# A gated recurrence on one core: the order of its products, a scan for the low parts, a moved sigmoid and 13 copies of the state

## The chip, the cores and the metric

The kernel runs on one core of one Trainium2 chip. The metric is the device time of the execution in microseconds. Three runs of the kernel before gave 1773.31, 1771.50 and 1773.34 us, median 1773.31.

## The reference

Two sequences of 1024 tokens with 256 features pass through two layers, each with a residual. Layer 0 is a modulated linear map and a feed-forward network whose operands are quantised to a 4-bit grid in blocks of 16. Layer 1 is a recurrence over the 1024 tokens and a mixture of 32 experts of 64 hidden units, of which each token takes the one with the largest router logit. What orders the work is the recurrence:

```
gates = xp_t + h @ Wr                    # h: 2 x 256, Wr: 256 x 768
f, o, g = split(gates, 3)
sf = sigmoid(f)
c_new = c * sf + (1 - sf) * tanh(g)
h_new = sigmoid(o) * tanh(c_new)
```

Step t + 1 needs h_new of step t in every one of its products, so the 1024 steps can only follow one another.

## The kernel before

**Staging.** The tokens are cut into 16 chunks (`c`) of 64 steps (`s`, a "place"), with both sequences side by side: one chunk is 128 token rows, one step has 2 columns. The features lie on the 128 partitions in two halves (`k` for the contracted half, `m` for the produced half). While chunk c runs through its recurrence, the engines also work on layer 0 of chunk c + 1 and on the experts of chunk c - 1. This background is written out by hand: a list of places says which piece (a product, a reduction, a copy) stands behind which step on each engine (`background`, `layer_one`, `layer_two`, `layer_two_rest`, `layer_two_last` on TensorE; `background` on ScalarE and VectorE). Every engine runs its own list in order and waits on semaphores. `idle` puts products on TensorE that nobody reads (512 columns each): two per step in chunk 0 at places without a piece of layer 0, two per step in chunk 15 at places where layer 0 has ended. In chunk 1 the second-layer products at places 2 to 9 are missing, since they belong to chunk c - 2 (`layer_two_rest`); from chunk 2 on there are three in each of those steps. Places 10, 11 and 12 carry no, two small and six small products.

**A step on TensorE** (`recurrent`, L345 to L384). h and Wr are each kept as a high and a low fp16 part, scaled by 16 and 32; three of the four products of parts are summed (high x high, low weight x high state, high weight x low state). A product loads a 128 x 128 block of weights and moves a 2-column state, repeated 16 times by a stride of zero, so 32 columns; the 16 sums lie side by side in the bank `gates`, and only the first is read. The seeds (the x part of the gates) are copied into the bank four steps at a time (`seed_gf`, `seed_o`). There are 24 products for g and f, 8 waiting for half 0 of the high state, 8 for half 1 and 8 for the low state, and then 12 for o. `gf_done` counts a half of f and g that is complete: half 0 after the 20th product, half 1 after the 24th. `o_done` follows the 36th. g's weights are doubled, so one sigmoid serves both: tanh(g) = 2 sigmoid(2g) - 1.

**A step on ScalarE** (`gate_functions`, L630): a sigmoid of f and g for each half into `fold` (L636, waits for `gf_done`), o's sigmoid into `so` (L640, waits for `o_done`), tanh of the cell for each half into `tc` (L644, waits for the cell), the copy of an earlier state into the history (L669), then the background.

**A step on VectorE** (`cell`, L867): a scan for each half that turns `fold` into the new cell (L875), at every fourth step a seed of f and g (L859), the high part of h for each half (L884, fp16 of 16 x so x tc), the whole h in fp32 (L885), a copy of the kept value for the next scan (L887), the low part of both halves as fp32 h minus the high part (L890, one subtraction), at every fourth step the seed of o (L864), then the background, among it the split of the hidden layer in two operations (L926, L928) at places 40 to 44, 46, 47 and 49.

Of the kernel before, what the change touches and what calls it, by code (L numbers as in the profile page):

```python
# [5 lines left out]
ALU = mybir.AluOpType  # L6
# [7 lines left out]
P = 128  # L14
# [9 lines left out]
NODE = 5  # L24


def build(nc, x, xt, condt, w_mod, w_gu, w_down, wk, wr, router, router_b, w1, b1, w2, b2, out):
# [16 lines left out]
    REP = 16  # L44
    LANE = 2 * B
    BLOCK = REP * LANE
# [3 lines left out]
    with ExitStack() as ctx:  # L50
# [6 lines left out]
        def sem(name):  # L57
# [66 lines left out]
        h16 = sb("h16", [P, 2, 2, KD, B], F16)  # L124
        fold = sb("fold", [P, W, NODE, 2])
        cells = sb("cells", [P, W, NODE])
        so = sb("so", [P, KD, B])
        tc = sb("tc", [P, KD, B])
        h32 = sb("h32", [P, KD, B])
# [36 lines left out]
        c_ready, u_kept, hi_ready, h_ready, lo_ready = (sem("c_ready"), sem("u_kept"), sem("hi_ready"), sem("h_ready"),  # L166
                                                        sem("lo_ready"))
# [104 lines left out]
        def _(pe):  # L272
# [73 lines left out]
            def recurrent(c, s):  # L346
# [3 lines left out]
                def pair(bk, lane, g, w, piece, m, k):  # L350
                    sums = gates[:, bk, col:col + BLOCK].rearrange("p (r q) -> p r q", q=LANE)
                    return pe.matmul(sums[:, :, lane * B:(lane + 1) * B],  # L352
                                     wr_h[:, w, k, g * D + m * P:g * D + (m + 1) * P],
                                     h16[:, s % 2, piece, k].unsqueeze(1).to_broadcast([P, REP, B]),
                                     start=False, stop=True, skip_group_check=True)

                for k in range(KD):
                    pe.wait_ge(hi_ready, KD * st + k + 1)
                    if k == 0 and s % SEED == 0:
                        pe.wait_ge(gf_seeded, c * (STEPS // SEED) + s // SEED + 1)  # L360
# [19 lines left out]
                for a, w in PARTS:  # L380
                    for m in range(KD):
                        for k in range(KD):
                            mm = pair(2, m, 1, w, a, m, k)
# [100 lines left out]
            def background(c, s):  # L484
# [3 lines left out]
                elif n == CH and s in first_places:  # L488
# [3 lines left out]
                    idle(mm_c, 2)  # L492
                if n < CH:
# [80 lines left out]
        def _(act):  # L574
# [90 lines left out]
            def keep_state(st):  # L665

                act.wait_ge(lo_ready, st + 1)
                c, s = divmod(st - 1, STEPS)
                act.activation(hist[:, c % 2, :, :, s::STEPS].rearrange("p a k b -> p (a k) b"),  # L669
                               h16[:, st % 2].rearrange("p a k b -> p (a k) b"), ACT.Copy).then_inc(hist_kept, 1)  # L670
# [84 lines left out]
        def _(v):  # L755
# [110 lines left out]

            def cell(c, s):  # L867
# [208 lines left out]
```

## Time and profile before

| | us |
|---|---|
| profiled execution, device time | 1773.68 |
| its span, first to last instruction | 1772.0 |
| TensorE products, busy | 1584.8 (89%), 41013 instructions |
| TensorE weight loads, busy | 1287.5 (73%) |
| VectorE, busy | 1208.0 (68%), 8715 instructions |
| ScalarE, busy | 938.3 (53%), 6699 instructions |
| mean granted TensorE clock | 0.980 of full speed |

The table is read with care: products are pipelined, so a busy TensorE row says only that some product is under way. In the rows below, PE is TensorE's products, PEld its weight loads, DVE VectorE, ACT ScalarE. A product's duration is its passage through the array; the next one starts long before it ends. The same holds for the short operations of the other two engines: their starts stand closer than their durations. The clock column is the share of full speed that was granted: 1.00 is 2.4 GHz, 0.50 is 1.2 GHz.

### The profile page before, as it was taken

The page shows a single profiled execution, that of the slowest core. Times are in us where ns is not written, and L with a number is a line of the kernel's source. Part 1 is how long each engine was busy: PE and PEld are TensorE (multiplying, and loading weights), DVE is VectorE, ACT ScalarE, POOL GpSimd, SP SyncE. Part 2 cuts the span into 40 slices and gives each one's busy share as a digit, 9 for nine tenths or more (in the row PEclk, how much of TensorE's full clock was granted, in tenths as well). Part 3 has the DMA queues.
Part 4 walks back from the last instruction along what each step waited for, and adds up shares of the span by engine and source line. Part 5 has one row for each costly group of instructions (what it writes and reads, how often), then busy time and mean ns, then how long its engine had stood idle before and what let it go on. Part 6 is the DMA issues. An engine that isn't in the chain of part 4 may idle for free.

```text
span 1772.0 us, 100043 instructions
## 1 busy us (share of the span) xinstructions
PE 1584.8 (89%) x41013; PEld 1287.5 (73%) x41013; DVE 1208.0 (68%) x8715; ACT 938.3 (53%) x6699; POOL 11.5 (1%) x12
## 2 busy tenths in 40 slices
PE   2799899999989999998999999899999989999897
PEld 1467677777777777777777777777777777777676
DVE  8677676766767676676767667576676767667564
ACT  1255555555555555555555555555554555555453
POOL 2000000000000000000000000000000000000000
PEclk9999899999999999999999999999999999999998
DMA  5000000000000000000000000000000000000000
GB/s 196 7 4 9 4 4 10 4 13 4 13 4 4 12 4 13 4 13 4 4 13 4 13 4 13 4 4 12 4 13 4 12 4 4 9 7 4 6 4 9
DMA packets 9579, 20.98 MB, mean 12 GB/s; under 512 B 1536, under 2 KB 7712, under 8 KB 8864
## 3 DMA queue, kind: packets, MB, share of 16 engines
q1 hardware_dynamic: 9120, 14.58, 2.4%
q8 instruction: 322, 5.28, 1.2%
q14 instruction: 137, 1.12, 0.2%
HBM read 12.48 MB, written 2.10 MB: 8 GB/s over the span
## 4 chain that ended last, share of the span: by engine, by line
PE 76%; ACT 10%; DVE 9%; issue 4%; DMA 0%; SPq 0%; DVEq 0%
PE gates L352 62%; ACT so L640 6%; DVE h L884 6%; ACT tc L644 4%; PE mm_c L327 3%; PE mm_a L308 2%; PE mm_b L308 2%; PE mm_c L308 1%; PE mm_a L341 1%; PE mm_c L341 1%; PE mm_b L341 1%; PE mm_a L276 1%; PE turn_b L400 1%; PE turn_b L482 1%; PE turn_b L421 0%
## 5 line engine op out<-in xcount | busy, mean ns | idle before, releaser
L352 PEld LDWEIGHTS gates<-h,wr_h 128*128 128x128 f16 x36864 | 993.5, 96 | 410.4 <-DVE h L884 403.4
L352 PE MATMUL gates<-h,wr_h 128*128 128x32 f16 x36864 | 1094.3, 177 | 135.7 <-DVE h L884 119.6
L636 ACT ACTIVATE fold<-gates 128x6 f32<-128x6 f32 x2048 | 283.9, 177 | 622.0 <-PE gates L352 621.9
L875 DVE TENSOR_TENSOR_SCAN cells<-fold 128x10 f32<-128x10 f32 x2048 | 284.7, 178 | 331.9 <-ACT fold L636 327.3
L884 DVE SCALAR_TENSOR_TENSOR h<-so,tc 128x2 f16<-128x2 f32 x2048 | 259.9, 160 | 187.4 <-ACT tc L644 162.2
L644 ACT ACTIVATE tc<-cells 128x2 f32<-128x2 f32 x2048 | 296.4, 196 | 0.0
L640 ACT ACTIVATE so<-gates 128x4 f32<-128x4 f32 x1024 | 177.2, 173 | 126.9 <-PE gates L352 0.9
L669 ACT ACTIVATE hist<-h 128x8 f16<-128x8 f16 x1024 | 231.3, 226 | 0.4 <-DVE h L890 0.4
L887 DVE COPY fold<-cells 128x4 f32<-128x4 f32 x1024 | 169.3, 165 | 0.0
L890 DVE TENSOR_TENSOR h<-h 128x4 f16<-128x4 f32 x1024 | 166.0, 162 | 2.1 <-issue 2.1
L885 DVE SCALAR_TENSOR_TENSOR h<-so,tc 128x4 f32<-128x4 f32 x1024 | 159.6, 156 | 0.0
L421 PE MATMUL turn_b<-w_h,hid_h 128*128 128x256 f16 x768 | 123.3, 271 | 0.7 <-DVE hid_h L928 0.7
L327 PE MATMUL mm_c<-wdown_t,hq_t 128*128 128x256 f32 x192 | 64.4, 420 | 0.7 <-ACT hq_t L608 0.7
L411 PE MATMUL mm_a<-hist,w_h 128*128 128x128 f16 x744 | 62.6, 221 | 0.0
L421 PEld LDWEIGHTS turn_b<-w_h,hid_h 128*128 128x128 f16 x768 | 57.0, 96 | 7.2 <-DVE hid_h L928 1.0
L411 PE MATMUL mm_b<-hist,w_h 128*128 128x128 f16 x744 | 61.8, 220 | 0.0
L928 DVE TENSOR_TENSOR hid_h<-hid,hid_h 128x256 f16<-128x256 f32 x128 | 54.5, 426 | 4.4
L859 DVE COPY gates<-xp_gf 128x48 f32<-128x48 f32 x256 | 49.9, 195 | 5.1 <-ACT xp_gf L620 5.1
L308 PE MATMUL mm_a<-wgu_t,oq_t 128*128 128x256 f32 x128 | 51.3, 493 | 0.7 <-ACT wgu_t L582 0.7
L411 PEld LDWEIGHTS mm_a<-hist,w_h 128*128 128x128 f16 x744 | 47.5, 98 | 0.0
L411 PEld LDWEIGHTS mm_b<-hist,w_h 128*128 128x128 f16 x744 | 46.9, 98 | 0.0
L864 DVE COPY gates<-xp_o 128x16 f32<-128x16 f32 x256 | 43.5, 170 | 0.7 <-issue 0.7
(159 smaller groups left out, 1129.8 us busy)
## 6 DMA issues: line engine op xcount, KB each, us to landing
w_s<-in_w SPq DMA_DIRECT2D x2, 2048.0 KB, 13.7
xt_s<-in_xt SPq DMA_DIRECT2D x16, 128.0 KB, 2.5
x_s<-in_x SPq DMA_DIRECT2D x16, 128.0 KB, 2.1
out<-y_s SPq DMA_DIRECT2D x16, 128.0 KB, 2.0
wq_s<-in_w_gu SPq DMA_DIRECT2D x3, 384.0 KB, 6.0
wr_s<-in_wr SPq DMA_DIRECT2D x1, 768.0 KB, 8.1
wk_s<-in_wk SPq DMA_DIRECT2D x1, 768.0 KB, 9.3
wq_s<-in_w_down SPq DMA_DIRECT2D x2, 352.0 KB, 8.3
```

The lines of the kernel that those rows point to most:

```text
L352: return pe.matmul(sums[:, :, lane * B:(lane + 1) * B], wr_h[:, w, k, g * D + m * P:g * D + (m + 1) * P], h16[:, s % 2, piece, k].unsqueez ...
L411: mm = pe.matmul(dst, w1_h[:, w, k, b0:b0 + P], hist[:, m % 2, a, k], start=False, stop=(a == LOW and k == KD - 1))
L421: mm = pe.matmul(turn_b[:, :D], hid_h[:, a, q, j * P:(j + 1) * P], w2_h[:, w, b0], start=False, stop=(b0 == NB - 1 and a == LOW), skip_gro ...
L636: act.activation(fold[:, m * B:(m + 1) * B].rearrange("p b i q -> p b (i q)")[:, :, 4:7], gates[:, m, col:col + 3 * B].rearrange("p (q b) ...
L640: act.activation(so[:].rearrange("p k b -> p (k b)"), gates[:, 2, col:col + W], ACT.Sigmoid, scale=1.0 / GATE_SCALE).then_inc(o_ready, 1)
L644: act.activation(tc[:, m], cells[:, m * B:(m + 1) * B, NODE - 1], ACT.Tanh).then_inc(tc_ready, 1)
L669: act.activation(hist[:, c % 2, :, :, s::STEPS].rearrange("p a k b -> p (a k) b"), h16[:, st % 2].rearrange("p a k b -> p (a k) b"), ACT.C ...
L875: v.tensor_tensor_scan(cells[:, m * B:(m + 1) * B].rearrange("p b i -> p (b i)"), half[:, :, 0], half[:, :, 1], 0.0, ALU.subtract, ALU.mul ...
L884: v.scalar_tensor_tensor(nxt[:, HIGH, m], so[:, m], H_SCALE, tc[:, m], ALU.mult, ALU.mult).then_inc(hi_ready, 1)
L885: v.scalar_tensor_tensor(h32[:], so[:], H_SCALE, tc[:], ALU.mult, ALU.mult).then_inc(h_ready, 1)
L887: v.tensor_copy(fold[:, :, 1, 0], cells[:, :, NODE - 2]).then_inc(u_kept, 1)
L890: v.tensor_tensor(nxt[:, LOW], h32[:], nxt[:, HIGH], ALU.subtract).then_inc(lo_ready, 1)
```

## The change

1. The order of the 24 products for f and g: all of half 0 for state half 0, all of half 1 for state half 0, then half 0 for state half 1 and the low parts, after which `gf_done` is counted for half 0 with the 16th product, then the same for half 1. `lo_ready` is counted for each half of the state.
2. On ScalarE o's sigmoid stands between the two tanhs. The three results go into one tile `pace` as [tanh, sigmoid, 0] for each column; `tc_ready` is counted once. The first high part waits for o's sigmoid, the second for the second tanh.
3. The state is held at a spacing of three elements, [0, h, -16] in its high part. The low part comes from a scan over five elements for each half, which computes 16 x tanh, x sigmoid, minus the high part; the fp32 h and its subtraction go.
4. A product repeats the state 13 times instead of 16 (26 columns); the blocks in the bank keep 64 columns.
5. In chunks 1 to 15 unread products (512 columns) stand at places 2 to 9 and 33 to 39 (one each) and at 10 and 12 (two each), ahead of the place's background.
6. At the start three memsets and one more wait prepare the tiles.

```diff
-    REP = 16
+    REP = 13
-    BLOCK = REP * LANE
+    BLOCK = 64
...
-                for k in range(KD):
-                    pe.wait_ge(hi_ready, KD * st + k + 1)
-                    ...
-                    for m in range(KD):
-                        for w in (HIGH, LOW):
-                            pair(m, 0, 2, w, HIGH, m, k)
-                            pair(m, 1, 0, w, HIGH, m, k)
-                pe.wait_ge(lo_ready, st + 1)
-                for m in range(KD):
-                    for k in range(KD):
-                        pair(m, 0, 2, HIGH, LOW, m, k)
-                        mm = pair(m, 1, 0, HIGH, LOW, m, k)
-                    mm.then_inc(gf_done, 1)
+                def product(bk, lane, g, w, part, m, k):
+                    sums = gates[:, bk, col:col + BLOCK].rearrange("p (r q) -> p r q", q=LANE)
+                    return pe.matmul(sums[:, :REP, lane * B:(lane + 1) * B],
+                                     wr_h[:, w, k, g * D + m * P:g * D + (m + 1) * P],
+                                     state[:, s % 2, part, k, :, 1].unsqueeze(1).to_broadcast([P, REP, B]),
+                                     start=False, stop=True, skip_group_check=True)
+                def gf(w, part, m, k):
+                    product(m, 0, 2, w, part, m, k)
+                    return product(m, 1, 0, w, part, m, k)
+                pe.wait_ge(hi_ready, KD * st + 1)
+                ...
+                for m in range(KD):
+                    gf(HIGH, HIGH, m, 0)
+                    gf(LOW, HIGH, m, 0)
+                pe.wait_ge(hi_ready, KD * st + 2)
+                gf(HIGH, HIGH, 0, 1)
+                gf(LOW, HIGH, 0, 1)
+                for k in range(KD):
+                    pe.wait_ge(lo_ready, KD * st + k + 1)
+                    mm = gf(HIGH, LOW, 0, k)
+                mm.then_inc(gf_done, 1)
+                gf(HIGH, HIGH, 1, 1)
+                gf(LOW, HIGH, 1, 1)
+                for k in range(KD):
+                    mm = gf(HIGH, LOW, 1, k)
+                mm.then_inc(gf_done, 1)
...
+                elif 1 <= c and (2 <= s < 11 or s == 12 or 33 <= s < 40):
+                    ...
+                    idle(mm_c, 2 if s in (10, 12) else 1)
...
+                act.wait_ge(c_ready, KD * st + 1)
+                act.activation(pace[:, 0, :, 0], cells[:, :B, NODE - 1], ACT.Tanh)
                 act.wait_ge(o_done, st + 1)
-                act.activation(so[:].rearrange("p k b -> p (k b)"), gates[:, 2, col:col + W], ACT.Sigmoid,
+                act.activation(pace[:, :, :, 1], gates[:, 2, col:col + W].rearrange("p (k b) -> p k b", b=B), ACT.Sigmoid,
                                scale=1.0 / GATE_SCALE).then_inc(o_ready, 1)
-                for m in range(KD):
-                    act.wait_ge(c_ready, KD * st + m + 1)
-                    act.activation(tc[:, m], cells[:, m * B:(m + 1) * B, NODE - 1], ACT.Tanh).then_inc(tc_ready, 1)
+                act.wait_ge(c_ready, KD * st + 2)
+                act.activation(pace[:, 1, :, 0], cells[:, B:, NODE - 1], ACT.Tanh).then_inc(tc_ready, 1)
...
+            def high_part(at, k):
+                v.scalar_tensor_tensor(state[:, at, HIGH, k, :, 1], pace[:, k, :, 1], H_SCALE, pace[:, k, :, 0], ALU.mult,
+                                       ALU.mult).then_inc(hi_ready, 1)
+            def low_part(at, k):
+                def run(t):
+                    return t.rearrange("p b i -> p (b i)")[:, :B * TRIO - 1]
+                v.tensor_tensor_scan(run(state[:, at, LOW, k]), run(pace[:, k]), run(state[:, at, HIGH, k]), H_SCALE, ALU.mult,
+                                     ALU.subtract).then_inc(lo_ready, 1)
...
-                nxt = h16[:, (s + 1) % 2]
-                for m in range(KD):
-                    v.wait_ge(tc_ready, KD * st + m + 1)
-                    v.scalar_tensor_tensor(nxt[:, HIGH, m], so[:, m], H_SCALE, tc[:, m], ALU.mult, ALU.mult).then_inc(hi_ready, 1)
-                v.scalar_tensor_tensor(h32[:], so[:], H_SCALE, tc[:], ALU.mult, ALU.mult).then_inc(h_ready, 1)
+                at = (s + 1) % 2
+                v.wait_ge(o_ready, st + 1)
+                high_part(at, 0)
+                v.wait_ge(tc_ready, st + 1)
+                high_part(at, 1)
+                for k in range(KD):
+                    v.wait_ge(hi_ready, KD * (st + 1) + k + 1)
+                    low_part(at, k)
                 v.wait_ge(c_ready, KD * (st + 1))
                 v.tensor_copy(fold[:, :, 1, 0], cells[:, :, NODE - 2]).then_inc(u_kept, 1)
-                v.wait_ge(h_ready, st + 1)
-                v.wait_ge(hi_ready, KD * (st + 2))
-                v.tensor_tensor(nxt[:, LOW], h32[:], nxt[:, HIGH], ALU.subtract).then_inc(lo_ready, 1)
```

## Rows read from the trace of the kernel before

**Rows 1.** The page's chain by line, then groups: count, busy us, mean ns.
```profile
PE gates L352 62%; ACT so L640 6%; DVE h L884 6%; ACT tc L644 4%; PE mm_c L327 3%; PE mm_a L308 2%; PE mm_b L308 2%; PE mm_c L308 1%; PE mm_a L341 1%; PE mm_c L341 1%; PE mm_b L341 1%; PE mm_a L276 1%; PE turn_b L400 1%; PE turn_b L482 1%; PE turn_b L421 0%
...
L352 PE MATMUL gates<-h,wr_h 128*128 128x32 f16 x36864 | 1094.3, 177 | 135.7 <-DVE h L884 119.6
...
L636 ACT ACTIVATE fold<-gates 128x6 f32<-128x6 f32 x2048 | 283.9, 177 | 622.0 <-PE gates L352 621.9
L875 DVE TENSOR_TENSOR_SCAN cells<-fold 128x10 f32<-128x10 f32 x2048 | 284.7, 178 | 331.9 <-ACT fold L636 327.3
...
L640 ACT ACTIVATE so<-gates 128x4 f32<-128x4 f32 x1024 | 177.2, 173 | 126.9 <-PE gates L352 0.9
```

**Rows 2.** Timeline, VectorE, first and last high part: start us, us, what, count.
```profile
84.18 0.25 DVE L884 SCALAR_TENSOR_TENSOR h<-so,tc 128x2 f16<-128x2 f32 x2
...
1749.64 0.16 DVE L884 SCALAR_TENSOR_TENSOR h<-so,tc 128x2 f16<-128x2 f32 x1 [0.23 <-ACT tc L644]
```

**Rows 3.** Sixty sigmoids of o in one stretch (windows); timeline of a plain step.
```profile
810.09:907.18 97.09, 10.38 (x60) 1.00 0.03 8
...
802.00 0.17 ACT L640 ACTIVATE so<-gates 128x4 f32<-128x4 f32 x1
802.07 0.20 ACT L644 ACTIVATE tc<-cells 128x2 f32<-128x2 f32 x1
...
802.17 0.20 ACT L644 ACTIVATE tc<-cells 128x2 f32<-128x2 f32 x1
...
802.30 0.26 DVE L884 SCALAR_TENSOR_TENSOR h<-so,tc 128x2 f16<-128x2 f32 x2 [0.21 <-ACT tc L644]
802.47 0.15 DVE L885 SCALAR_TENSOR_TENSOR h<-so,tc 128x4 f32<-128x4 f32 x1
...
802.66 0.16 DVE L890 TENSOR_TENSOR h<-h 128x4 f16<-128x4 f32 x1
...
802.52 1.04 PE L352 MATMUL gates<-h,wr_h 128*128 128x32 f16 x35 [0.21 <-DVE h L884]
...
803.22 0.28 ACT L636 ACTIVATE fold<-gates 128x6 f32<-128x6 f32 x2 [0.24 <-PE gates L352]
```

**Rows 4.** Timeline, ScalarE, the two tanhs of a step with a late scan.
```profile
1404.93 0.21 ACT L644 ACTIVATE tc<-cells 128x2 f32<-128x2 f32 x1
...
1405.05 0.19 ACT L644 ACTIVATE tc<-cells 128x2 f32<-128x2 f32 x1
```

**Rows 5.** Timeline, VectorE, behind a step with a seed and a hidden split.
```profile
781.04 0.17 DVE L864 COPY gates<-xp_o 128x16 f32<-128x16 f32 x1
781.12 0.28 DVE L926 CAST hid_h<-hid 128x256 f16<-128x256 f32 x1
781.44 0.43 DVE L928 TENSOR_TENSOR hid_h<-hid,hid_h 128x256 f16<-128x256 f32 x1
781.78 0.25 DVE L875 TENSOR_TENSOR_SCAN cells<-fold 128x10 f32<-128x10 f32 x2
```

**Rows 6.** Timeline, TensorE, a step with expert products; unread products in chunk 15.
```profile
1058.60 1.06 PE L352 MATMUL gates<-h,wr_h 128*128 128x32 f16 x36
...
1059.57 0.50 PE L411 MATMUL mm_a<-hist,w_h 128*128 128x128 f16 x6
...
1717.89 0.59 PE L482 MATMUL mm_c<-wr_h 128*128 128x512 f16 x2
...
1718.65 0.20 PE L352 MATMUL gates<-h,wr_h 128*128 128x32 f16 x2
```

**Rows 7.** Windows of L640 at the low clock (busy, count, clock); timeline, TensorE, two steps.
```profile
195.40:212.40 17.00, 1.73 (x10) 0.50 0.02 4
...
sum 54.50, ACT 5.23; mean ACT 0.52
...
1147.28 1.17 PE L352 MATMUL gates<-h,wr_h 128*128 128x32 f16 x36
...
1149.28 1.17 PE L352 MATMUL gates<-h,wr_h 128*128 128x32 f16 x36
```

More of the change, by code:

```diff
@@ L24 @@
 NODE = 5
+TRIO = 3
 def build(nc, x, xt, condt, w_mod, w_gu, w_down, wk, wr, router, router_b, w1, b1, w2, b2, out):
@@ L121, in build @@
         xp_o = sb("xp_o", [P, STEPS, W])
-        h16 = sb("h16", [P, 2, 2, KD, B], F16)
+        pace = sb("pace", [P, KD, B, TRIO])
+        state = sb("state", [P, 2, 2, KD, B, TRIO], F16)
         fold = sb("fold", [P, W, NODE, 2])
         cells = sb("cells", [P, W, NODE])
-        so = sb("so", [P, KD, B])
-        tc = sb("tc", [P, KD, B])
-        h32 = sb("h32", [P, KD, B])
         hist = sb("hist", [P, 2, 2, KD, P], F16)
@@ L165, in build @@
         gf_ready, o_ready, tc_ready = sem("gf_ready"), sem("o_ready"), sem("tc_ready")
[L166 to L167 removed]
+        c_ready, u_kept, hi_ready, lo_ready = sem("c_ready"), sem("u_kept"), sem("hi_ready"), sem("lo_ready")
         logits_done, top_ready = sem("logits_done"), sem("top_ready")
@@ L348, in recurrent @@
                 st = c * STEPS + s
-                def pair(bk, lane, g, w, piece, m, k):
+                def product(bk, lane, g, w, part, m, k):
                     sums = gates[:, bk, col:col + BLOCK].rearrange("p (r q) -> p r q", q=LANE)
-                    return pe.matmul(sums[:, :, lane * B:(lane + 1) * B],
+                    return pe.matmul(sums[:, :REP, lane * B:(lane + 1) * B],
                                      wr_h[:, w, k, g * D + m * P:g * D + (m + 1) * P],
-                                     h16[:, s % 2, piece, k].unsqueeze(1).to_broadcast([P, REP, B]),
+                                     state[:, s % 2, part, k, :, 1].unsqueeze(1).to_broadcast([P, REP, B]),
@@ L366, in recurrent @@
-                pe.wait_ge(lo_ready, st + 1)
-                for m in range(KD):
-                    for k in range(KD):
-                        pair(m, 0, 2, HIGH, LOW, m, k)
-                        mm = pair(m, 1, 0, HIGH, LOW, m, k)
-                    mm.then_inc(gf_done, 1)
+                def gf(w, part, m, k):
+                    product(m, 0, 2, w, part, m, k)
+                    return product(m, 1, 0, w, part, m, k)
+                pe.wait_ge(hi_ready, KD * st + 1)
+                if s % SEED == 0:
+                    pe.wait_ge(gf_seeded, c * (STEPS // SEED) + s // SEED + 1)
@@ L382, in recurrent @@
                         for k in range(KD):
-                            mm = pair(2, m, 1, w, a, m, k)
+                            mm = product(2, m, 1, w, a, m, k)
                 mm.then_inc(o_done, 1)
@@ L492, in background @@
                     idle(mm_c, 2)
+                elif 1 <= c and (2 <= s < 11 or s == 12 or 33 <= s < 40):
+                    if s == 2:
+                        pe.wait_ge(xp_ready, 3 * (c + 1))
+                    elif s == 33 and n < CH:
+                        pe.wait_ge(hh_ready, 3 * n + 3)
+                    idle(mm_c, 2 if s in (10, 12) else 1)
                 if n < CH:
@@ L665, in keep_state @@
             def keep_state(st):
-                act.wait_ge(lo_ready, st + 1)
+                act.wait_ge(lo_ready, KD * (st + 1))
                 c, s = divmod(st - 1, STEPS)
                 act.activation(hist[:, c % 2, :, :, s::STEPS].rearrange("p a k b -> p (a k) b"),
-                               h16[:, st % 2].rearrange("p a k b -> p (a k) b"), ACT.Copy).then_inc(hist_kept, 1)
+                               state[:, st % 2, :, :, :, 1].rearrange("p a k b -> p (a k) b"), ACT.Copy).then_inc(hist_kept, 1)
             def split_high(i):
@@ L970, in _ @@
             v.tensor_scalar(ys[:], cond_s[:], D ** -0.5, None, ALU.mult)
-            at = linked(v.tensor_scalar(h16[:, 0, HIGH], cond_s[:], H_SCALE, None, ALU.mult))
+            v.memset(pace[:, :, :, 2], 0.0)
+            v.memset(state[:, :, HIGH, :, :, 0].rearrange("p a k b -> p a (k b)"), 0.0)
+            at = linked(v.memset(state[:, :, HIGH, :, :, 2].rearrange("p a k b -> p a (k b)"), -H_SCALE))
+            v.wait_ge(chain, at)
+            at = linked(v.tensor_scalar(state[:, 0, HIGH, :, :, 1], cond_s[:], H_SCALE, None, ALU.mult))
             v.wait_ge(chain, at)
@@ L979, in _ @@
             v.tensor_tensor(wmod2[:], wmod_s[:], wmod_s[:], ALU.mult).then_inc(squared, 1)
-            v.scalar_tensor_tensor(h16[:, 0, LOW], cond_s[:], H_SCALE, h16[:, 0, HIGH], ALU.mult,
-                                   ALU.subtract).then_inc(lo_ready, 1)
+            at = linked(v.scalar_tensor_tensor(state[:, 0, LOW, :, :, 1], cond_s[:], H_SCALE, state[:, 0, HIGH, :, :, 1], ALU.mult,
+                                               ALU.subtract))
+            v.wait_ge(chain, at)
+            v.engine_nop().then_inc(lo_ready, KD)
             v.engine_nop().then_inc(hi_ready, KD)
```

2 lines of the change are left out of this document (removed).

## The prediction, made before the change was run

> **What bounds the kernel now.** I read the chain that ended last first: the recurrent products (L352) hold 62% of the span, o's sigmoid (L640), L884 and tanh (L644) most of the rest [rows 1]. That names a loop but not which wait in it ends last, so the timeline came next. The span is start, loop and tail: the first high part (L884) starts at 84.18 us, the last at 1749.64 [rows 2]; 1023 steps lie between (1665.5 us) and 22.4 us behind. A plain step takes 1.618 us at most: 60 sigmoids of o stand in 97.1 us [rows 3], a few thousandths of it small disturbances; I use 1.617. 1023 x 1.617 = 1654.2, so 11.3 us are excess.
>
> Inside a step, counted from L884's start (802.30) [rows 3], the first product starts at +0.22. After a gap of 0.04 the others follow at 0.025 (35 in 1.04: less 0.18 for the last and 0.015 for that gap, over 34), so the last of the 36 starts at +1.11. Fold (L636) starts at +0.92. o's sigmoid starts 0.30 before L884 (802.00), so at +1.32, which is 0.21 behind the last product (0.176 its passage [rows 1], 0.035 handover). Tanh starts 0.07 later, takes 0.20, and L884 stands 0.03 behind its end: 1.11 + 0.21 + 0.07 + 0.20 + 0.03 = 1.62. The bound is this ring: 36 products, o's sigmoid, tanh 0 behind it, the high part. The gates of f and g are not last: fold at +0.92, scan 0.177 + 0.033 later at +1.13, its end at +1.31; tanh could start at +1.34 and starts at +1.39 only because ScalarE has o's sigmoid in front.
>
> **The change, part by part.** *Order of products.* Half 0's sums end with the 16th product, not the 20th; half 1's with the 24th, as before. So fold 0 comes 4 x 0.025 = 0.10 earlier, at +0.82, the scan at +1.03, tanh 0 at 1.03 + 0.178 + 0.033 = +1.24 [rows 1].
>
> *o's sigmoid between the tanhs.* o's products allow it at +1.32; tanh 0, now in front, allows it one ScalarE spacing after +1.24. No row has this pair. What follows a tanh starts 0.095 later where the tanh stood on its predecessor's heels (802.07 to 802.17) [rows 3], 0.11 to 0.12 where the tanh had waited for a late scan (1404.93 to 1405.05) [rows 4]. Here it waits for its scan, so I take 0.11: +1.35. With 0.173 for the sigmoid [rows 1] and 0.033 of handover the high part is at +1.557; thirteen copies let the product through 6 columns sooner, 2 ns at 2.4 GHz. Plain step: **1.555 us**, between 1.525 (o's products alone) and 1.575.
>
> *Half 1.* Tanh 1 at 1.23 + 0.178 + 0.033 = +1.44 is free of the sigmoid (1.35 + 0.07); its high part comes at +1.67, +0.12 of the next step. TensorE can use it 0.22 later, +0.34, and wants it at the ninth product, +0.43. No wait.
>
> *Low parts.* L885 and L890 go (off the ring); two scans of 5 elements come. VectorE: high 0 at 0, high 1 at +0.12, low 0 at +0.20, low 1 0.035 behind the end of high 1 (L890 follows L885's end so; L884 takes 0.16 [rows 3]), +0.315. Bounds for the scan: 0.15 (L885, 4 elements, no recursion) and 0.178 (L875, 10 elements) [rows 1, 3]; I take 0.168. With 0.06 to TensorE (L884's end to the product at 802.52) the part is there at +0.54; the 15th product, its first reader, is due at 0.26 + 13 x 0.025 = +0.585, its weights 0.025 before. The cover is 0.02 to 0.04; each 10 ns beyond it cost 10 us in the run. The Trainium skill, "DVE: opcode table, instruction layouts, handler registers and perf-mode slots", section 6, says that the built-in scan runs at half throughput, which speaks against a scan in place of a subtraction. On 5 elements that is an estimated 5 ns; 0.178 for 10 elements beside 0.16 for L890 agrees with so small a price.
>
> *13 copies.* 512 columns take 0.21 each (two in 0.59, less 0.17 of passage behind the columns, over two) and 128 columns 0.056 (six in 0.50, less 0.22) [rows 6]; a straight line would give 32 columns 0.017, and they stand 0.025 apart. So something other than columns sets it, and 26 change nothing. The read with a spacing of three is in no row: bounds 0.020 (in proportion to columns) and 0.056 (the next row up); I take 0.025, the row it is nearest to.
>
> *VectorE behind the step.* The copy of u now starts at about +0.40 and background at +0.48, instead of +0.24 and +0.44; the first scan is due at +1.03 instead of +1.13. A split of the hidden layer takes 0.32 (L926) and then 0.34 until the scan can start [rows 5]: free at +1.14, late by 0.11, at six of 64 steps; two more carry a seed of 0.08 in front, late by 0.19. Until now the slack in front of tanh took this; now it passes through tanh and sigmoid into the ring. With 0.06 at the step of a seed and the longest reduction: 6 x 0.11 + 2 x 0.19 + 0.06 = 1.10 us a chunk, 16.5 in 15 chunks; in chunk 0 five steps with two background operations, 0.8.
>
> *Unread products.* 0.21 each. At places 33 to 39 TensorE's background starts its last product 1.25 into the step (1058.60 to 1059.57 + 0.50 - 0.22) and is free at 1.30 [rows 6]; with the unread one 1.52, under 1.555. The others end earlier. They cost nothing while the step is longer than that. What they may buy: at a granted clock of 0.50 (1.2 GHz) ten light steps took 17.0 us, and steps with large fp32 background 2.00 (1147.28 to 1149.28) [rows 7]. All such stretches in the loop hold 31 steps in 54.5 us: 54.5 - 31 x 1.617 = 4.4 us [rows 7]. I leave 0.8, mostly for chunk 15's last steps, which get no unread product.
>
> *What remains.* Of the excess 11.3 - 4.4 = 6.9; about 1 us of it is edges of those stretches and 0.5 chunk 15, so 5.4 stay. In chunk 15, 11 steps with two unread and three real products are bound by TensorE: the next step's first product stands 0.76 behind the first unread one (1717.89, 1718.65), which itself starts at 0.91, so 1.67 [rows 6]; they stay, 11 x 0.11 = 1.2. The memsets at the start stand ahead of the loop, once: nothing.
>
> **Sum.** 84.2 + 1023 x 1.555 (1590.8) + 16.5 + 0.8 + 0.8 + 5.4 + 1.2 + 22.4 = 1722.1, and 1.7 around the span (1773.68 less 1772.0): **1724 us**. The profiled execution stood 0.4 above the median of the runs; nothing is scaled.
>
> **Rivals.**
> A. Tanh 0 does not delay the sigmoid: plain step 1.525 to 1.54, less of VectorE's lateness passes (12 for 17): 1688 to 1703. For it the 0.095 spacing, against it rows 4.
> B. Low part 1 is late and the 15th product waits. A scan of 0.21 would stall it by about 0.02 (1744), one of 0.23 by 0.04 or more (1765). Against: no VectorE row this small is above 0.18.
> C. The clock falls in more places. The longest fall to 1.2 GHz (from 195.4 us [rows 7]) lies at places 5 to 13 of chunk 1, where second-layer products are still missing and TensorE had only its 36 products in most steps, and each of these now does less. The Trainium skill, "TensorE: Matmul & The Clock Gate", Part 1, states that the low level is the default and activity lifts it; the trace agrees with falls in light stretches. If all went at 1.2 GHz, light steps would take 1.555 + 0.083 = 1.64 and the 26 of 64 with large fp32 products 2.00: mean 1.79, 1935 us. It decides from the point where 50 us are spent: 115 steps at 0.44. Against: chunks 2 to 14 keep real products at most places, and unread ones fill those where it fell.
> D. The spacing of three slows the products' reads: 35 distances take the ring of o back to 1.617 at 0.0277; at 0.033 the step is 1.80, 1975 us.
> E. No gain: handovers and background eat it, about 1771.
>
> **How the numbers follow.** Forecast 0.62 (own range 1708 to 1738), A 0.12, B 0.13, C 0.05, D 0.04, E 0.04. The time is the forecast's. The range takes in most of A from 1698 and of B up to 1750, and leaves out some 2 in 10. 0.2% (3.5 us) is about what a measurement of this kernel tells from no change: faster 0.88, same 0.03 (in E), slower 0.09 (C, D).
>
> **What would show it.** Plain steps of 1.555, o's sigmoid 0.11 behind tanh 0, L884's successor 0.03 behind its end; where the sigmoid stands 0.21 behind the last product, it is A. A gap before the 15th product is B. Of a chunk, steps 41 and 45 at 1.74, their neighbours with a hidden split at 1.66. Distances of 0.025; granted clock 1.00 from 192 to 212 us. I am wrong in the main if plain steps stay above 1.59.

## The result, and the profile after

The changed kernel takes **1724.23 us** (median of four runs, 1722.79 to 1724.72) beside 1772.49 for the kernel before: a ratio of 0.9727, 95% interval 0.9715 to 0.9739. The prediction was 1724. The profiled execution took 1722.79 with a span of 1721.1, 1.7 around it as before. Line numbers have moved: products L351, fold L650, the cells' scan L902, tanh 0 L654, o's sigmoid L656, tanh 1 L659, high parts L883, low scans L891, the copy of u L918, unread products L488.

The page of the changed kernel, its chain by line and then groups (count, busy us, mean ns), beside [rows 1]:

```profile
PE gates L351 50%; PE mm_c L488 4%; DVE state L883 4%; DVE cells L902 4%; ACT pace L654 4%; ACT fold L650 3%; PE turn_b L427 3%; PE mm_b L307 2%; PE mm_a L307 2%; PE mm_c L307 1%; ACT pace L656 1%; PE mm_c L326 1%; PE turn_b L488 1%; PE mm_a L417 1%; PE mm_a L340 1%
...
L351 PE MATMUL gates<-state,wr_h 128*128 128x26 f16 x36864 | 1121.9, 180 | 41.7 <-DVE state L883 16.8
L650 ACT ACTIVATE fold<-gates 128x6 f32<-128x6 f32 x2048 | 363.2, 177 | 520.0 <-PE gates L351 466.8
L902 DVE TENSOR_TENSOR_SCAN cells<-fold 128x10 f32<-128x10 f32 x2048 | 357.6, 178 | 238.2 <-ACT fold L650 172.2
...
L891 DVE TENSOR_TENSOR_SCAN state<-pace,state 128x5 f16<-128x5 f32 x2048 | 299.6, 169 | 0.0
```

The products' share of the chain fell from 62% to 50% and that of o's sigmoid from 6% to 1%; fold (3%) and the cells' scan (4%), which the chain before hardly had, are in it now. The 4% of the unread products (L488) are no cost by themselves: without them the plain step is the same, as a run below shows. One thing stands out in the groups: a product with 26 columns takes a mean of 180 ns, one with 32 took 177 [rows 1]. Fewer columns, and slower.

First and last high part in the timeline of VectorE, and 29 sigmoids of o in a stretch of steps with little in them (windows: stretch, its length, busy us, count, granted clock, DMA share and GB/s), as [rows 2, 3]:

```profile
84.11 0.31 DVE L883 SCALAR_TENSOR_TENSOR state<-pace 128x2 f16<-128x2 f32 x2
1698.79 0.30 DVE L883 SCALAR_TENSOR_TENSOR state<-pace 128x2 f16<-128x2 f32 x2
```

```profile
806.20:851.53 45.33, 4.79 (x29) 1.00 0.02 4
```

The loop takes 1614.7 us (1615.5 predicted), a step of that stretch 45.33 / 29 = 1.563, an undisturbed one 1.560. One of them in the timeline, all engines, start and length in us, as [rows 3]:

```profile
806.42 0.31 DVE L883 SCALAR_TENSOR_TENSOR state<-pace 128x2 f16<-128x2 f32 x2
...
806.64 1.09 PE L351 MATMUL gates<-state,wr_h 128*128 128x26 f16 x36
806.64 0.30 DVE L891 TENSOR_TENSOR_SCAN state<-pace,state 128x5 f16<-128x5 f32 x2
...
807.25 0.39 ACT L650 ACTIVATE fold<-gates 128x6 f32<-128x6 f32 x2 [0.35 <-PE gates L351]
807.46 0.39 DVE L902 TENSOR_TENSOR_SCAN cells<-fold 128x10 f32<-128x10 f32 x2
...
807.67 0.20 ACT L654 ACTIVATE pace<-cells 128x2 f32<-128x2 f32 x1
807.78 0.17 ACT L656 ACTIVATE pace<-gates 128x4 f32<-128x4 f32 x1
807.88 0.21 ACT L659 ACTIVATE pace<-cells 128x2 f32<-128x2 f32 x1
807.98 0.16 DVE L883 SCALAR_TENSOR_TENSOR state<-pace 128x2 f16<-128x2 f32 x1
```

Subtract 806.42 and the prediction's steps stand there: fold at +0.83 (predicted 0.82), the scan at +1.04 (1.03), tanh 0 at +1.25 (1.24), o's sigmoid 0.11 behind it (0.11), the next high part at +1.56 (1.557). Tanh no longer waits for the sigmoid, the sigmoid waits for tanh. PE's row has no wait in brackets: the 36 products run through.

A step with a seed and a hidden split, VectorE and ScalarE, as [rows 5]:

```profile
853.30 0.31 DVE L883 SCALAR_TENSOR_TENSOR state<-pace 128x2 f16<-128x2 f32 x2
...
853.80 0.17 DVE L879 COPY gates<-xp_o 128x16 f32<-128x16 f32 x1
853.88 0.28 DVE L954 CAST hid_h<-hid 128x256 f16<-128x256 f32 x1
854.20 0.43 DVE L956 TENSOR_TENSOR hid_h<-hid,hid_h 128x256 f16<-128x256 f32 x1
854.54 0.25 DVE L902 TENSOR_TENSOR_SCAN cells<-fold 128x10 f32<-128x10 f32 x2
855.05 0.26 DVE L883 SCALAR_TENSOR_TENSOR state<-pace 128x2 f16<-128x2 f32 x2 [0.26 <-ACT pace L656]
```

The scan starts at +1.24 instead of +1.04, and the step takes 1.745: of the lateness of 0.20 the next high part gets 0.185.

The granted clock where it had been low before [rows 7], where it is low now, and at the end (windows of L351: length, busy us of TensorE and of its weight loads, clock):

```profile
195.40:212.40 17.00, 11.86 (x396) 10.79 (x393) 1.00 0.02 5
867.80:871.20 3.40, 2.28 (x73) 2.08 (x72) 0.50 0.38 116
...
1697.20:1707.50 10.30, 1.14 (x36) 1.04 (x36) 0.50 0.05 15
```

The long stretch is at full clock. Eight falls of 3.4 to 6.8 us are left in the loop, all at places 49 to 53 of a chunk (chunks 2, 3, 7 to 10, 12 and 14), where before there was one; a step with large fp32 products inside one takes up to 2.00 instead of 1.56.

### The profile page after: what moved, and what is told of

It is laid out like the page before. It is cut to its first block, busy times and chain, and to the rows that moved or that the text cites. A ratio compares the mean times of both kernels' runs of the same rounds, so it can differ in the third digit from the quotient of the medians.

```text
span 1721.1 us, 99594 instructions
## 1 busy us (share of the span) xinstructions
PE 1628.0 (95%) x41298; PEld 1342.8 (78%) x41298; DVE 1325.1 (77%) x8718; ACT 1068.4 (62%) x6699; POOL 11.5 (1%) x12
## 4 chain that ended last, share of the span: by engine, by line
PE 74%; DVE 13%; ACT 8%; issue 4%; DMA 0%; SPq 0%; DVEq 0%
PE gates L351 50%; PE mm_c L488 4%; DVE state L883 4%; DVE cells L902 4%; ACT pace L654 4%; ACT fold L650 3%; PE turn_b L427 3%; PE mm_b L307 2%; PE mm_a L307 2%; PE mm_c L307 1%; ACT pace L656 1%; PE mm_c L326 1%; PE turn_b L488 1%; PE mm_a L417 1%; PE mm_a L340 1%
## 5 line engine op out<-in xcount | busy, mean ns | idle before, releaser
L351 PEld LDWEIGHTS gates<-state,wr_h 128*128 128x128 f16 x36864 | 1022.6, 96 | 274.2 <-DVE state L883 254.7
L351 PE MATMUL gates<-state,wr_h 128*128 128x26 f16 x36864 | 1121.9, 180 | 41.7 <-DVE state L883 16.8
L650 ACT ACTIVATE fold<-gates 128x6 f32<-128x6 f32 x2048 | 363.2, 177 | 520.0 <-PE gates L351 466.8
L902 DVE TENSOR_TENSOR_SCAN cells<-fold 128x10 f32<-128x10 f32 x2048 | 357.6, 178 | 238.2 <-ACT fold L650 172.2
L883 DVE SCALAR_TENSOR_TENSOR state<-pace 128x2 f16<-128x2 f32 x2048 | 311.3, 167 | 116.9 <-ACT pace L656 23.4
L891 DVE TENSOR_TENSOR_SCAN state<-pace,state 128x5 f16<-128x5 f32 x2048 | 299.6, 169 | 0.0
L654 ACT ACTIVATE pace<-cells 128x2 f32<-128x2 f32 x1024 | 209.3, 204 | 47.4 <-DVE cells L902 8.1
L684 ACT ACTIVATE hist<-state 128x8 f16<-128x8 f16 x1024 | 226.6, 221 | 0.3 <-DVE state L891 0.3
L659 ACT ACTIVATE pace<-cells 128x2 f32<-128x2 f32 x1024 | 210.0, 205 | 0.0
L656 ACT ACTIVATE pace<-gates 128x4 f32<-128x4 f32 x1024 | 168.5, 165 | 0.0
L918 DVE COPY fold<-cells 128x4 f32<-128x4 f32 x1024 | 164.2, 160 | 0.0
L488 PE MATMUL mm_c<-wr_h 128*128 128x512 f16 x343 | 119.5, 376 | 0.0
```

The source lines that it names most:

```text
L351: return pe.matmul(sums[:, :REP, lane * B:(lane + 1) * B], wr_h[:, w, k, g * D + m * P:g * D + (m + 1) * P], state[:, s % 2, part, k, :, 1 ...
L488: pe.matmul(bk[:], wr_h[:, HIGH, 0, :P], wr_h[:, HIGH, 0, :4 * P], start=True, stop=True)
L650: act.activation(fold[:, m * B:(m + 1) * B].rearrange("p b i q -> p b (i q)")[:, :, 4:7], gates[:, m, col:col + 3 * B].rearrange("p (q b) ...
L654: act.activation(pace[:, 0, :, 0], cells[:, :B, NODE - 1], ACT.Tanh)
L656: act.activation(pace[:, :, :, 1], gates[:, 2, col:col + W].rearrange("p (k b) -> p k b", b=B), ACT.Sigmoid, scale=1.0 / GATE_SCALE).then_ ...
L659: act.activation(pace[:, 1, :, 0], cells[:, B:, NODE - 1], ACT.Tanh).then_inc(tc_ready, 1)
```

## The experiments

Each ratio is to the kernel before, from runs on the same chip (medians of before 1773.0 to 1773.4). The first edits the kernel before; the others edit the changed kernel, or add to one another as told.

**The order of products alone, in the kernel before.** Its own sigmoid, tanh and low parts stay; only the loop over the 36 products is replaced by the new one.

> The kernel before with the new order of the 24 products alone (half 0 complete with the 16th), 16 copies, ScalarE as before. Theory (the ring of before runs over the 36 products, o's sigmoid and tanh 0 behind it): fold 0 comes 0.10 earlier and waits in vain, plain step 1.617, 1773, no change. Rival (the earlier half is itself the gain): about 1725 to 1740.

Measured: 1835.94, ratio 1.0356 (1.0335 to 1.0377). VectorE and TensorE in the timeline of one step (brackets: idle time before it, and who ended it):

```profile
858.00 0.25 DVE L890 SCALAR_TENSOR_TENSOR h<-so,tc 128x2 f16<-128x2 f32 x2 [0.21 <-ACT tc L650]
...
858.22 1.13 PE L352 MATMUL gates<-h,wr_h 128*128 128x32 f16 x36 [0.55 <-DVE h L890]
858.36 0.16 DVE L896 TENSOR_TENSOR h<-h 128x4 f16<-128x4 f32 x1
```

36 products at 0.025 and the first gap of 0.039 would take 0.039 + 34 x 0.025 + 0.176 = 1.065; they take 1.13. The low part (L896) ends at 858.52, the 13th product starts at 858.58, 0.047 later than its turn: in the new order it is the first reader of a low part, in the old one it was the 17th. The 14th again stands 0.039 behind it, 0.014 more than the others. The step takes 1.680, 0.063 more than before. The expectation of no change missed this. The new order needs an earlier low part.

**The low parts by a subtraction again.**

```
-    low_part(at, k)            # a scan of 5 elements per half
+    v.scalar_tensor_tensor(h32, pace[.., 1], H_SCALE, pace[.., 0], mult, mult)
+    v.tensor_tensor(state[.. LOW ..], h32, state[.. HIGH ..], subtract)
```

> The changed kernel with the low parts of both halves by the whole h in fp32 and one subtraction, as before, instead of two scans. Theory: the subtraction starts at +0.41, the part reaches TensorE at +0.63, the 13th product waits some 0.08 for it, and fold 0 with it: plain step 1.64, about 1805 us. Rival (the low part has slack, the scans are only another way): 1724.

Measured: 1884.17, ratio 1.0628 (1.0607 to 1.0649), 160 us above the changed kernel.

```profile
879.19 0.15 DVE L916 SCALAR_TENSOR_TENSOR h<-pace 128x4 f32<-128x4 f32 x1
879.19 1.26 PE L353 MATMUL gates<-state,wr_h 128*128 128x26 f16 x36
879.43 0.17 DVE L919 TENSOR_TENSOR state<-h,state 128x4 f16<-128x4 f32 x1
```

The subtraction starts 0.24 behind the product of h, not 0.19 as in the kernel before [rows 3], and 0.46 behind the high part (878.97). The products take 1.26 instead of 1.09: the 13th stands at +0.69 instead of +0.54. The direction was as expected, the size twice as large. (The plain step was to be 1.64 and is 1.726.) With the run above this settles what the scans are for. They don't save VectorE time (two of 0.17 for 0.15 + 0.17); they drop a chain of two operations and let each half come by itself.

**The old order of products, with everything else changed.**

> The changed kernel with the product order of before (half 0 complete with the 20th product), o's sigmoid still between the tanhs. Theory: fold 0, scan, tanh 0 and with them o's sigmoid all 0.10 later, plain step 1.66, about 1828 us, slower than the kernel before. Rival (order is worth little once the sigmoid has moved): at most 1740.

Measured: 1810.18, ratio 1.0211 (1.019 to 1.0231). In ScalarE's rows of one step (high part at 845.96) fold stands at +0.94, tanh 0 at +1.36 and the sigmoid, at +1.47, 0.11 behind:

```profile
846.90 0.28 ACT L645 ACTIVATE fold<-gates 128x6 f32<-128x6 f32 x2 [0.51 <-PE gates L351]
847.32 0.21 ACT L649 ACTIVATE pace<-cells 128x2 f32<-128x2 f32 x1
847.43 0.16 ACT L651 ACTIVATE pace<-gates 128x4 f32<-128x4 f32 x1
```

The step takes 1.657, as expected; the total is 18 us less than expected, mainly because the expectation took over VectorE's lateness: all excess over the plain step is some 6 us here, 18.8 in the changed kernel.

**o's sigmoid ahead of both tanhs**, as before, with the rest of the change.

```
+    act.wait_ge(o_done, st + 1);  sigmoid(o)
     for m in range(KD): act.wait_ge(c_ready, KD * st + m + 1);  tanh(m)
```

> The changed kernel with o's sigmoid ahead of both tanhs again, the high part of a half waiting for its tanh. Theory: o's sigmoid starts 0.21 behind the last product (+1.35, the products now being slower), tanh 0 0.07 later, its 0.20 and 0.03 to the high part: plain step 1.65, about 1815 us, slower than the kernel before. Rival (the order of products and the low parts carry the gain): at most 1735.

Measured: 1802.17, ratio 1.0166 (1.0145 to 1.0186). High part at 841.55:

```profile
842.90 0.17 ACT L654 ACTIVATE pace<-gates 128x4 f32<-128x4 f32 x1
842.97 0.29 ACT L658 ACTIVATE pace<-cells 128x2 f32<-128x2 f32 x2
```

The sigmoid starts at +1.35, where its own products allow it, and tanh 0 stands at its heels at +1.42; the step takes 1.65, as expected (the total again holds less lateness, 1.7 us of excess). So the new order of products and the new order on ScalarE are one edit: every kernel that has one of them without the other stands 29 to 63 us above the kernel before, and with both, and the scans, it stands 48 below.

These prices hold more than the missing edit. In the first run it is the late low part. In this one the last product starts at +1.145 instead of the +1.106 of the kernel before, since the products stand further apart (the runs on the layout below show why), and that is the whole of the 0.036 by which its step is longer: the new order and the scans, without the new order on ScalarE, are by this estimate worth nothing. In the run with the old order the 20th product starts 0.020 later for the same reason, which leaves about 1.64, an estimate, beside 1.617. Neither was run with the state laid out otherwise.

**No unread products at the light places**; those of chunk 0, and of chunk 15 where it has no next chunk to prepare, stay.

```
-    elif 1 <= c and (2 <= s < 11 or s == 12 or 33 <= s < 40):
+    elif False:
```

> The changed kernel without the unread products in chunks 1 to 15 (those of chunk 0 and at the ends in chunk 15 stay). Theory: the low clock comes back in chunk 1 from place 3 on and around place 12 of other chunks; light steps there 1.64, steps with large background 2.0; plain step unchanged at 1.560; 1729 to 1734. Rival 1 (they buy nothing and cost queue time): 1720 to 1724. Rival 2 (with 26 columns the clock would fall in most chunks for long): above 1750.

Measured: 1743.52, ratio 0.9835 (0.982 to 0.9849): 19.3 above the changed kernel, outside what was expected. The same stretch of the first row below was at 1.00 in the changed kernel; the second holds places 12 to 15 of chunk 2, and the products' rows of places 14 and 15 follow:

```profile
191.80:208.90 17.10, 14.01 (x390) 0.50 0.01 4
...
304.50:311.30 6.80, 6.50 (x155) 0.50 0.02 6
```

```profile
308.01 1.16 PE L351 MATMUL gates<-state,wr_h 128*128 128x26 f16 x36
310.01 1.16 PE L351 MATMUL gates<-state,wr_h 128*128 128x26 f16 x36
```

The clock falls at place 12 of every chunk from 2 to 14 (in the kernel before at places 12 or 13 of eight) and at place 50 of every chunk from 1 to 14. Two steps with large fp32 products fall into each stretch at place 12 and take 2.00. Over chunks 1 to 14 the steps hold 25.9 us of excess outside places 41 to 48, beside 6.3 in the changed kernel. The plain step is the same 1.560 in both: the unread products act on the clock only. The expectation took the kernel before for the measure of how often it falls; with steps 0.06 shorter, products of 26 columns and the same background it falls more often. Which of the two does it was not separated here; the padded pair at the end shows that the width alone can. That is the weak form of rival C.

**Sixteen copies instead of thirteen.**

```
-    REP = 13
+    REP = 16
```

> The changed kernel with 16 copies (32 columns) instead of 13. Theory (the number of copies is worth only the passage): passages 0.176 and 0.188, distances as with 13, plain step 1.563, 1726 to 1728, fewer stretches at the low clock near places 49 to 53. Rival 1 (13 copies cause the uneven distances): 0.025 everywhere, 1.551, about 1715. Rival 2 (13 copies are a good part of the gain): above 1740.

Measured: 1818.99, ratio 1.0263 (1.0247 to 1.0278). This was the largest miss. The products of a plain step (start, length of all 36):

```profile
850.69 1.20 PE L351 MATMUL gates<-state,wr_h 128*128 128x32 f16 x36
```

The products that read half 0's high part, the first eight, stand 25 ns apart (38 behind the first), as ever; of the next sixteen most follow after 32 to 33, of the last twelve after 26 to 32. In the changed kernel the first eight stand 25 apart and the others 25 to 27. And single passages have two lengths, 173 or 184 to 185 ns with 13 copies, by the operand: high part of half 0 and low part of half 1 are quick, high part of half 1 and low part of half 0 slow. In memory a half's state takes 12 bytes, its two elements 6 apart: at bytes 2 and 8, 14 and 20 (high), 26 and 32, 38 and 44 (low). The slow ones are the two pairs with a multiple of 16 between them, counted from the tile's start. In ScalarE's rows of the same step (high part at 850.47)

```profile
851.76 0.20 ACT L654 ACTIVATE pace<-cells 128x2 f32<-128x2 f32 x1
851.93 0.18 ACT L656 ACTIVATE pace<-gates 128x4 f32<-128x4 f32 x1
```

the sigmoid stands 0.168 behind tanh 0 and 0.217 behind the last product (+1.242): here o's products set it, which is the ring of rival D, and the step takes 1.667.

**Each half in 16 bytes of its own**, thirteen copies.

```
-    state = sb("state", [P, 2, 2, KD, B, TRIO], F16)
+    state = sb("state", [P, 2, 2, KD, 8], F16)     # elements at 1 and 4 of 8
```

> The changed kernel, with each half of a part of the state in 16 bytes of its own (8 fp16 elements, 6 used) instead of 12. In the changed kernel products whose two state elements lie on both sides of a 16-byte boundary (high part of half 1, low part of half 0) have a passage of 0.185 us and stand 0.026 to 0.027 apart, the others 0.173 and 0.025. Theory (the crossing does it): every passage 0.173, every distance 0.025, the last of 36 products 0.888 behind the first instead of 0.920, fold 0 0.011 earlier, plain step 1.549, about 1713 us. Rival (13 copies, or the new order over the banks, make the distances uneven): 0.185 stays, plain step 1.560, 1724.

Measured: 1706.63, ratio 0.963 (0.9614 to 0.9646), 17.6 faster than the changed kernel. The same row of this kernel with tanh 0 and the sigmoid of its step, and the products' group on the page:

```profile
799.85 1.07 PE L351 MATMUL gates<-state,wr_h 128*128 128x26 f16 x36
...
800.87 0.20 ACT L654 ACTIVATE pace<-cells 128x2 f32<-128x2 f32 x1
800.98 0.16 ACT L656 ACTIVATE pace<-gates 128x4 f32<-128x4 f32 x1
```

```profile
L351 PE MATMUL gates<-state,wr_h 128*128 128x26 f16 x36864 | 1094.0, 174 | 46.1 <-DVE state L883 16.9
```

Every passage is 173 to 174 (the first 187), every distance 25 but the one behind the first product. Fold comes at +0.820, the step takes 1.545 (1.549 and 1713 us were expected; where the 4 ns between lie stands below, with the plain step). The last product now starts at +1.114, so its sums allow the sigmoid at 1.114 + 0.21 = +1.32; it starts at +1.354, 0.110 behind tanh 0. That is the test of rival A, and it fails: tanh sets the sigmoid. The changed kernel alone could not tell, since there the sigmoid stands 0.111 behind tanh 0 and also 0.222 behind the last product.

**The same with sixteen copies.**

> Each half of the state in 16 bytes of its own, and 16 copies of it in a product instead of 13. Theory (a column costs more than the spacing of issue only where the two elements it repeats lie across a 16-byte line; without that the number of copies is hidden, and the miss with 16 copies came from the crossing alone): all distances 25 ns, passages about 176 (6 columns more than 173), plain step 1.547, 1709 us (1707 to 1712), within 3 us of the same kernel with 13 copies (1706.6). Rival (a spread read costs by its columns wherever it lies, and thirteen copies are what hides it): distances 27 and more, plain step above 1.58, 1745 us or more.

Measured: 1705.96 (1705.68 to 1705.98), ratio 0.9621 (0.9608 to 0.9634), plain step 1.547; 1 us below the expected range, and as near to the run above as expected.

```profile
798.78 1.07 PE L351 MATMUL gates<-state,wr_h 128*128 128x32 f16 x36
```

```profile
L351 PE MATMUL gates<-state,wr_h 128*128 128x32 f16 x36864 | 1095.1, 177 | 50.9 <-DVE state L883 21.1
```

In the packed layout three copies fewer are worth 94.8 us (1818.99 less 1724.23), in the padded one nothing (-0.7). So neither the spread of three nor the columns cost anything by themselves. Thirteen copies hide most of the price of a layout that the change brought in with the low scans.

**The hidden split's two operations at places of their own** (16 places, 40 to 57, instead of 8), thirteen copies, packed.

```
+    halves_at = (40, 41, 42, 43, 44, 46, 47, 49, 50, 51, 52, 53, 54, 55, 56, 57)
+    hid_halves = {p: (i // 4, i // 2 % 2, (i % 2,)) for i, p in enumerate(halves_at)}
```

> The changed kernel with the hidden split's two operations at places of their own (16 steps with one each, up to place 57) instead of both in one step at eight. Theory (VectorE's background makes the first scan late in steps 41 to 51): these steps fall from 1.60 to 1.75 to about 1.56, 0.75 us a chunk, 1712 to 1714. Rival (they are late by TensorE's or ScalarE's background at these places): 1722 to 1725.

Measured: 1714.4, ratio 0.9673 (0.9657 to 0.9689), 0.4 above the upper end of what was expected. Steps 41 to 47 take 1.56. Steps 48 and 49 take 1.653 and 1.660, which VectorE does not explain; the rows of TensorE do:

```profile
860.12 0.70 PE L326 MATMUL mm_c<-wdown_t,hq_t 64*128 64x256 f32 x2
860.75 1.09 PE L351 MATMUL gates<-state,wr_h 128*128 128x26 f16 x36
861.78 0.69 PE L406 MATMUL turn_b<-b_s,oh_t 32*128 32x256 f32 x2
862.40 1.10 PE L351 MATMUL gates<-state,wr_h 128*128 128x26 f16 x36
```

The next step's first product stands 0.62 to 0.63 behind the first product of these fp32 pairs, at steps 48 and 49, and so at +0.31 of its step instead of +0.22. In the changed kernel, whose steps are longer here by VectorE's lateness, it is still +0.22 at step 48 and +0.25 at step 49.

**Padding and places together.**

> Each half of the state in 16 bytes of its own, and the two operations of each hidden split at places of their own. Theory (the two gains stand on different links and add up): plain step 1.545, steps 41 to 47 at 1.545 to 1.57, steps 48 and 49 still 1.65 because TensorE's background there takes longer than the step; 1706.6 less 9.8 = 1697 us (1694 to 1700). Rival (with a shorter step the single operations on VectorE no longer fit and are late again): 1701 or more.

Measured: 1696.67, ratio 0.9569 (0.9556 to 0.9582). The gains add up: 1724.23 - 17.6 - 9.8 = 1696.8.

**And the unread products moved**: one more at places 49 and 50, one instead of two from place 44 of chunk 15 on.

> The kernel with both of these edits, with an unread product more at places 49 and 50 (where the clock falls in most chunks) and with one unread product instead of two at places 45 and later of chunk 15. Theory: the clock stays up at places 49 and 50 (some ten falls of 3.4 us, with about 0.15 to 0.25 us lost in each, 2 us together), chunk 15's eleven TensorE-bound steps go from 1.69 to about 1.56 (1.4 us), 1694 us (1690 to 1697). Rival (the unread products lengthen steps 49 to 51, which are bound by TensorE, by 0.1 to 0.2 in each of 15 chunks, and the clock falls in chunk 15 again): 1698 to 1702, no better than the kernel without them.

Measured: **1694.18** (1693.16 to 1694.95), ratio 0.9554 (0.9541 to 0.9567), the fastest here. Places 49 to 51 of chunk 7 in the kernel without the moved products (first row) and chunk 15's end; then nearly the same stretches with them:

```profile
854.44:858.50 4.06, 2.83 (x94) 2.63 (x94) 0.58 0.32 101
1670.80:1681.10 10.30, 1.14 (x36) 1.04 (x36) 0.50 0.05 15
```

```profile
853.00:857.20 4.20, 2.95 (x104) 2.76 (x105) 1.00 0.31 94
1665.00:1678.60 13.60, 3.14 (x105) 2.84 (x101) 0.50 0.04 11
```

No fall is left at places 49 to 53, and steps 48 and 49 are no longer than without the unread products. In chunk 15 the TensorE-bound steps are gone (1.4 us above the plain step became 0.1, place 43 left out, which is 0.52 longer in both), and the final fall begins in the third step from the end (1665.0) instead of the last (1670.8), where it costs about 0.05 a step. One fall of 6.8 us is left in the loop behind chunk 0, at places 5 to 9 of chunk 1, in spite of the unread products there.

## Why the prediction was right

By the terms of its sum, each beside what the changed kernel's trace holds (excess over the plain step, us; VectorE's are steps 33, 41 to 45, 47, 48 and 50 as they are in a chunk without a fall):

| Term | Predicted | Measured |
|---|---|---|
| plain step x 1023 | 1.555: 1590.8 | 1.560: 1595.9 |
| VectorE late, 15 chunks | 16.5 | 12.3 |
| chunk 0 | 0.8 | 0.8 |
| clock | 0.8 | 2.7 |
| chunk 15 | 1.2 | 1.5 |
| what remains | 5.4 | 1.5 |
| loop | 1615.5 | 1614.7 |

The mechanism held at each step: fold 0.09 earlier (0.10 predicted), the ring through tanh 0 and then the sigmoid, 0.11 from the one to the other, no wait for the low parts, TensorE-bound steps in chunk 15. That the total came within 1 us is luck besides: the plain step was 5.1 us too small, the rest 5.9 too large.

*The plain step.* Mis-sized was the products' distance, "I take 0.025, the row it is nearest to". The spacing of three had no row, and the bounds 0.020 to 0.056 held the truth. But the question was put as one of spacing, when it was one of where the elements lie: the padded kernel has the same spacing and 25 everywhere, and takes 1.545. The 16th product, which ends half 0's sums, starts at +0.620 (+0.611 in the padded kernel), and the sigmoid at +1.363 instead of the predicted +1.351. Of these 12 ns nine came back by a term that was too large: from the sigmoid's start to the high part the prediction counted 0.173 + 0.033 = 0.206, and there are 0.197, the sigmoid taking 0.165. The 2 ns that the prediction took off for narrower products make up the 5. Of the 15 ns between the changed and the padded kernel 9 lie ahead of the sigmoid's start and 6 behind it, where it takes 0.158. It is the shorter the longer ago the last product ended (0.173 with 0.037 in the kernel before, 0.165 with 0.048 in the changed one, 0.158 with 0.067 in the padded one); why is open. Rival D was real with a small size, a mean distance of (1.141 - 0.259) / 34 = 0.0259 beside its break-even of 0.0277, and with three copies more, at a mean distance of 0.0289, it decided: 1819. Its chance of 0.04 was too small. "So something other than columns sets it, and 26 change nothing" is right for a plain read and wrong for this one.

*Half 1 and the low parts.* The low part was to be there at +0.54 and came later, because high part 1 starts at +0.142 instead of +0.12 and its low part at +0.345 instead of +0.315. It ends at +0.519 and is usable 0.056 later (the handover of the first experiment), +0.575; the 15th product starts at +0.595. The cover is 0.02, the lower end of the forecast's, and only because the products had slipped by 0.01 too. The two subtraction runs show that the price beyond it is as steep as said. The scan takes 0.169 (0.168 taken). The Trainium skill, "DVE: opcode table, instruction layouts, handler registers and perf-mode slots", section 6, has the built-in scan at half throughput, an estimated 5 ns here; the trace agrees with so little: 169 ns for 5 elements beside 167 for the high parts (L883, 2 elements) and 160 for the copy of u (L918, 4).

*VectorE's lateness.* The prediction let a hidden split start at +0.48 and the scan wait 0.11 for it; it starts at +0.45, the scan is due at +1.04, and it waits 0.07: step 42 takes 1.621. A split with a seed in front costs 0.185 (0.19 taken). Steps 41 and 45 were to be at 1.74 and their neighbours at 1.66; they are at 1.745, 1.695 and 1.62. Only steps 47 and 50, which like 41 follow a step without a split, are as forecast, at 1.666. What the forecast missed: behind a late step the two high parts stand 0.093 apart instead of 0.142, so everything VectorE does in the next step is 0.05 earlier, and a row of late steps costs less than each alone.

*The clock.* The unread products do on the whole what the prediction gave them (the fall at 195 to 212 is gone), and without them the kernel pays 19.3, not the 4.4 that the kernel before paid. What was missed are the new falls at places 49 to 53. The Trainium skill, "TensorE: Matmul & The Clock Gate", Part 1, says that the low level is the default and activity lifts it; the runs agree at places 12 and 50, where the falls go with an unread product and come back without it. They agree less well in chunk 1: four kernels with all unread products there (padded with 13 copies, split places, both, and the last one) fall for 3.4 to 6.8 us somewhere in places 5 to 11, so the clean stretch of the changed kernel's profile is in part luck.

*What remains.* The 5.4 us of small excess were carried over from the kernel before unread, and only 1.5 came. Some 2.4 of them can be named. Nine single steps of the kernel before are 0.16 to 0.33 longer than the plain one; in six of these VectorE stands idle ahead of the subtraction that makes the low part, as in chunk 9, place 28 (high part at 1064.86, where L890 is otherwise due at +0.36):

```profile
1065.57 0.16 DVE L890 TENSOR_TENSOR h<-h 128x4 f16<-128x4 f32 x1 [0.30 <-issue]
```

In the other three it stands idle ahead of o's seed. The first experiment, which keeps the subtraction, has all nine at the very same places; the changed kernel has no such stop. What holds VectorE there the traces do not show.

Rival A fell by the 0.110 in the padded kernel; B did not happen, with 0.02 to spare; C came in miniature and is bought off by the unread products; E never came near.

## What to carry to other kernels

When a ring has two nearly equal arms, edits to one arm are worth nothing or less until the other is moved too: here the kernel with its new order of products alone, and the changed kernel less any one of its three edits to the ring, all stand above the kernel before (in part by the late low part and by the slower reads of the new layout), and only the set gains. When a change alters the layout of what an engine reads, look up the byte addresses of the elements that one instruction repeats, and try a padded layout before shaving the instruction count or columns. After a ring gets shorter, go again through what had slack in it: the background on VectorE, the background on TensorE and the granted clock each came back as a cost of some microseconds and could be bought back by moving them.

## What the runs showed of the hardware

A moving operand that repeats two fp16 elements with a multiple of 16 bytes between them (counted from the start of its tile; the addresses in memory are in no trace) is read more slowly than one whose elements share 16 bytes. With 26 columns the passage is 184 to 185 ns instead of 173 and the next product follows after 26 to 27 instead of 25; with 32 columns 189 to 196 instead of 176, and 28 to 33. Where slow products follow one another, 26 to 27 and 32 to 33, that is about 1 ns per column, beside the 25 ns that products of either width otherwise stand apart. A spacing of 6 bytes inside the 16 costs nothing.

The padded kernel with 32 columns kept the clock up at places 49 to 53 in all chunks, without a further unread product; with 26 columns, and the same number of products at the same distances, it fell there in nine chunks (one profiled execution of each). Places 48 to 50 of chunk 7 (window of L351):

```profile
857.00:861.20 4.20, 2.91 (x103) 2.61 (x99) 1.00 0.22 68
```

What in the wider product makes the difference was not tried.
